# Laying x into PSUM with identity matmuls ahead of the attention mixing, and a rewritten softmax chain

**Profile.** The page is one execution under the profiler, slowest core; times in us unless marked ns, Lnnn a source line. Parts: engine busy times, 40 slices in busy tenths (PEclk is TensorE's granted clock), DMA queues, the critical chain, the costliest instruction groups (busy, mean ns, idle before and its releaser), DMA issues. The chain is left out here.

```text
span 442.0 us, 14000 instructions; the slowest of 8 cores (438.3 to 442.0 us)
## 1 busy us (share of the span) xinstructions
PE 373.5 (84%) x5074; PEld 332.9 (75%) x5074; DVE 287.2 (65%) x1304; ACT 193.6 (44%) x613; POOL 193.4 (44%) x410
## 2 busy tenths in 40 slices
PE   0559787559989999568999998589999968999996
PEld 0449686258979998368989997378988857889885
DVE  6826898664477656853476657867777745777774
ACT  1521556245565665345576664267117780111110
POOL 4112000024566677224445556245555534555763
PEclk9998799659999999659999999659999985999998
DMA  6576920025222200024222200000000000000011
GB/s 168 153 156 169 278 51 0 0 55 130 48 58 56 60 4 2 0 61 98 54 54 62 54 1 1 1 4 4 4 4 5 4 3 3 4 5 4 22 30 31
DMA packets 16341, 21.01 MB, mean 48 GB/s; under 512 B 9584, under 2 KB 10624, under 8 KB 16240
## 3 DMA queue, kind: packets, MB, share of 16 engines
q1 hardware_dynamic: 13824, 12.38, 12.7%
q0 software_dynamic: 2016, 6.96, 6.0%
q10 hardware_dynamic: 432, 0.78, 0.7%
HBM read 7.72 MB, written 0.79 MB: 19 GB/s over the span
## 5 line engine op out<-in xcount | busy, mean ns | idle before, releaser
L821 PE MATMUL bank<-fronts,w_part 112*128 112x32 bf16 x2298 | 112.0, 182 | 8.6 <-DVE fronts L1490 4.6
L597 POOL TENSOR_TENSOR below<-fronts 112x64 f32<-112x64 f32 x260 | 75.6, 291 | 76.2 <-DVE fronts L1471 55.3
L821 PEld LDWEIGHTS bank<-fronts,w_part 112*128 112x128 bf16 x2298 | 88.5, 98 | 24.3 <-issue 3.3
L844 PE MATMUL bank<-fronts,w_part 112*128 112x64 bf16 (+1 forms) x1155 | 81.8, 199 | 0.0
L1471 DVE TENSOR_TENSOR fronts<-bank,below 112x32 f32<-112x32 f32 x514 | 73.6, 182 | 6.8 <-PE bank L821 3.3
L734 PE MATMUL bank<-w_conv,taps 128*128 128x288 f32 x504 | 77.1, 299 | 0.1
L734 PEld LDWEIGHTS bank<-w_conv,taps 128*128 128x128 f32 x504 | 70.3, 188 | 1.1 <-issue 0.3
L844 PEld LDWEIGHTS bank<-fronts,w_part 112*128 112x128 bf16 x1155 | 53.8, 99 | 0.0
L523 POOL TENSOR_TENSOR qk_lo<-qk_now,qk_hi 128x384 fp32r<-128x384 f32 x30 | 31.4, 1051 | 48.6 <-ACT v_ring L1001 42.7
L861 PE MATMUL bank<-fronts,one_part 112*128 112x128 bf16 (+3 forms) x195 | 43.9, 232 | 0.8 <-ACTq L1089 0.5
L999 ACT CAST qk_hi<-bank 128x192 fp32r<-128x192 f32 x64 | 21.2, 331 | 48.5 <-PE bank L741 37.6
(11 more groups left out here) (189 smaller groups left out, 658.8 us busy)
## 6 DMA issues: line engine op xcount, KB each, us to landing
taps<-xm SPq DMA_DIRECT2D x19, 160.0 KB, 2.5
taps<-xh SPq DMA_DIRECT2D x31, 80.0 KB, 2.3
raw<-in_raw_small POOLq DMA_DIRECT2D x2, 720.0 KB, 6.8
raw<-in_taps POOLq DMA_DIRECT2D x2, 720.0 KB, 8.0
taps<-xm SPq DMA_DIRECT2D x21, 63.0 KB, 5.8
taps_c<-taps SPq DMA_DIRECT2D x30, 40.0 KB, 2.0
raw<-in_taps POOLq DMA_DIRECT2D x2, 576.0 KB, 8.0
taps_c<-taps SPq DMA_DIRECT2D x30, 36.0 KB, 2.0
```

Source lines behind the costliest of these rows:

```text
L597: pool.tensor_tensor(below[0:SPAN, s % BELOWS, at:, :], fronts[0:SPAN, s, at:2, 1:1 + U], upper(s, at, 2 - at)[:, :, 1:1 + U], ALU.subtrac ...
L821: mm = pe.matmul(out, w_part[part][0:SPAN, 3 * way + du, :], front[:, :, du:du + U], start=first and du == 0, stop=last and du == 2, skip_ ...
L844: pe.matmul(rest_out(m, part, len(piece)), w_part[order][0:SPAN, 3 * rest_way(run_, m, part) + du, :], front[:, :, du:du + U], start=order ...
```

**Old kernel.**

| what | us |
|---|---|
| median of 3 runs | 444.67 (444.4 to 446.17) |
| profiled execution, own time | 444.05 |
| profiled execution, span of the slowest core (core 5) | 442.0 |
| spans of the eight cores | 438.3 to 442.0 |
| mean granted TensorE clock of core 5 | 0.912 |
| TensorE busy in 74.0 to 80.5 us | 1.49 of 6.50 |
| VectorE, ScalarE busy in 74.0 to 80.5 us | 3.62, 3.56 of 6.50 |
| granted clock in 76 to 77, 77 to 78 us | 1.00, 0.94 |
| first matmul of the next convolution | 94.06 |

**Task.**

```python
q, k = _l2norm(q), _l2norm(k)                       # over the 4096 pixels
attn = jnp.einsum('bhdn,bhen->bhde', q, k) * SCALE  # 6 x 6 per head
attn = jax.nn.softmax(attn, axis=-1)
out = jnp.einsum('bhde,bhen->bhdn', attn, v)
out = conv1x1(out.reshape(b, c, h, w), w_proj)
x = x + out                                         # L0, then
x = x + L1(_gn(x)); x = x + L2(_gn(x)); x = x + L3(_gn(x))
```

**Change tried.** x of all four pairs is put into four PSUM banks by matmuls with the identity, three of them ahead of the projection and one behind it; the mixing matmuls accumulate onto them. ScalarE copies each sum back to x_rows, and makes the two halo rows. VectorE keeps the statistics. In the softmax, the gram is read from PSUM instead of from copies; the sign of the scores is turned, so that the row minimum serves as the bias of Exp (with scale -1), which also sums its rows; attn and mix_w are each written by one VectorE instruction.

```diff
-        ps_mix = [bank[6], bank[5]]
+        ps_mix = [bank[5], bank[2], bank[4], bank[6]]
@@ tensor
             pe.matmul(bank[0][0:C, 0:C], ones48[0:C, :], a2[0:C, :], start=True, stop=True).then_inc(att_pe, 1)
-            pe.wait_ge(att_dve, 2)
+            def keep_x(e):
+                if e == PAIRS - 1:
+                    pe.wait_ge(v_chan_ready, PAIRS)
+                pe.matmul(ps_mix[e][:, :], eye, x_pair(e), start=True, stop=False)
+
+            for e in range(PAIRS - 1):
+                keep_x(e)
+            pe.wait_ge(att_dve, 3)
             pe.matmul(bank[1][0:CQ, 0:HALF], flat(attn[0:C]), w_projT[0:C, :], start=True, stop=True).then_inc(att_pe, 1)
-            pe.wait_ge(att_act, 4)
+            keep_x(PAIRS - 1)
+            pe.wait_ge(mix_ready, 1)
             for e in range(PAIRS):
-                pe.wait_ge(v_chan_ready, e + 1)
-                wait(pe, mix_added, e - 1)
-                pe.matmul(ps_mix[e % 2][:, :], flat(mix_w[0:CQ]), v_chan[0:CQ, e, :], start=True, stop=True).then_inc(mixed, 1)
+                pe.matmul(ps_mix[e][:, :], flat(mix_w[0:CQ]), v_chan[0:CQ, e, :], start=False, stop=True).then_inc(mixed, 1)
@@ scalar
-            act.wait_ge(att_dve, 1)
-            act.activation(r2[0:C, :], r1[0:C, :], ACT.Sqrt, bias=zero[0:C, :], scale=1.0).then_inc(att_act, 1)
             act.wait_ge(att_pe, 1)
             act.activation(a3[0:C, :], bank[0][0:C, 0:C], ACT.Sqrt, bias=zero[0:C, :], scale=1.0).then_inc(att_act, 1)
+            act.wait_ge(att_dve, 2)
+            act.activation(r2[0:C, :], r1[0:C, :], ACT.Sqrt, bias=zero[0:C, :], scale=1.0).then_inc(att_act, 1)
+            act.wait_ge(att_act, 2)
             act.wait_ge(att_sub, 1)
-            act.activation(a2[0:C, :], a1[0:C, :], ACT.Exp, bias=zero[0:C, :], scale=1.0).then_inc(att_exp, 1)
-            act.wait_ge(att_pe, 2)
-            for b in range(2):
-                act.activation(mix_w[0:CQ, b, :], bank[1][0:CQ, 0:HALF], ACT.Identity, bias=zero[0:CQ, :], scale=selects[0:CQ, 3 + b:4 + b]).then_inc(att_act, 1)
+            act.activation(a2[0:C, :], a1[0:C, :], ACT.Exp, bias=r4[0:C, :], scale=-1.0, accum_out=r1[0:C, :]).then_inc(att_exp, 1)
+            for e in range(PAIRS):
+                act.wait_ge(mixed, e + 1)
+                act.copy(x_pair(e), ps_mix[e][:, :]).then_inc(mix_added, 1)
+            act.wait_ge(mix_added, PAIRS)
+            for slab in (1, SLABS - 2):
+                act.copy(*halo(slab)).then_inc(halo_done, 1)
@@ vector
             dve.wait_ge(gram_done, 1)
-            dve.tensor_copy(gram[0:C, 0:2, :], ps_gram[0:C, 0:2 * HALF].rearrange("p (a b) -> p a b", b=HALF)[:, :, 0:C])
-            dve.tensor_copy(gram[0:C, 2, :], ps_gram[HALF:HALF + C, HALF:HALF + C]).then_inc(gram_saved, 1)
-            dve.wait_ge(gram_saved, 1)
-            then_wait(dve.tensor_tensor(A1, gram[0:C, 0, :], eye[0:C, 0:C], ALU.mult))
-            then_wait(dve.tensor_reduce(R1, A1, AX_X, ALU.add))
-            dve.tensor_tensor(A2, gram[0:C, 2, :], eye[0:C, 0:C], ALU.mult).then_inc(att_dve, 1)
+            dve.tensor_tensor(A2, ps_gram[HALF:HALF + C, HALF:HALF + C], eye[HALF:HALF + C, HALF:HALF + C], ALU.mult).then_inc(att_dve, 1)
+            then_wait(dve.tensor_tensor(A1, ps_gram[0:C, 0:C], eye[0:C, 0:C], ALU.mult))
+            dve.tensor_reduce(R1, A1, AX_X, ALU.add).then_inc(att_dve, 1)
             dve.wait_ge(att_act, 1)
-            then_wait(dve.tensor_scalar(R2, R2, L2_EPS, None, ALU.max))
-            then_wait(dve.reciprocal(R3, R2))
-            dve.wait_ge(att_act, 2)
             then_wait(dve.tensor_scalar(A3, A3, L2_EPS, None, ALU.max))
             then_wait(dve.reciprocal(A1, A3))
-            then_wait(dve.scalar_tensor_tensor(out=A1, in0=A1, scalar=float(HD) ** -0.5, in1=gram[0:C, 1, :], op0=ALU.mult, op1=ALU.mult))
+            dve.wait_ge(att_act, 2)
+            then_wait(dve.tensor_scalar(R2, R2, L2_EPS, None, ALU.max))
+            dve.reciprocal(R3, R2).then_inc(dve_step, 1)
+            then_wait(dve.scalar_tensor_tensor(out=A1, in0=A1, scalar=-float(HD) ** -0.5, in1=ps_gram[0:C, HALF:HALF + C], op0=ALU.mult, op1=ALU.mult), 2)
             then_wait(dve.scalar_tensor_tensor(out=A1, in0=A1, scalar=R3, in1=head_mask[0:C, :], op0=ALU.mult, op1=ALU.add))
-            then_wait(dve.tensor_reduce(R4, A1, AX_X, ALU.max))
-            dve.tensor_scalar(A1, A1, R4, None, ALU.subtract).then_inc(att_sub, 1)
+            dve.tensor_reduce(R4, A1, AX_X, ALU.min).then_inc(att_sub, 1)
             dve.wait_ge(att_exp, 1)
-            then_wait(dve.tensor_reduce(R1, A2, AX_X, ALU.add))
             then_wait(dve.reciprocal(R2, R1))
-            for b in range(2):
-                ins = dve.tensor_scalar(attn[0:C, b, :], A2, R2, None, ALU.mult)
-            ins.then_inc(att_dve, 1)
+            dve.tensor_scalar(attn[0:C, :, :], A2.unsqueeze(1).broadcast_to([C, 2, C]), R2, None, ALU.mult).then_inc(att_dve, 1)
+            dve.wait_ge(att_pe, 2)
+            dve.tensor_tensor(mix_w[0:CQ, :, :], bank[1][0:CQ, 0:HALF].unsqueeze(1).broadcast_to([CQ, 2, HALF]),
+                              selects[0:CQ, 3:5].unsqueeze(2).broadcast_to([CQ, 2, HALF]), ALU.mult).then_inc(mix_ready, 1)
...
             for e in range(PAIRS):
-                dve.wait_ge(mixed, e + 1)
-                dve.tensor_tensor(x_pair(e), ps_mix[e % 2][:, :], x_pair(e), ALU.add).then_inc(mix_added, 1)
                 dve.wait_ge(mix_added, e + 1)
                 dve.bn_stats(x_stats[:, e, :], x_pair(e)).then_inc(x_stat, 1)
-                for slab in {0: [1], PAIRS - 1: [SLABS - 2]}.get(e, []):
-                    dve.tensor_copy(*halo(slab)).then_inc(halo_done, 1)
```

More of the change, by code:

```diff
@@ L84, in build @@
         fold_in = put("fold_in", 2, 3 * C)
-        gram = put("gram", 3, C)
         a1, a2, a3 = put("a1", C), put("a2", C), put("a3", C)
@@ L178, in build @@
         second_centre, second_rows = sem("second_centre"), sem("second_rows")
-        att_conv, att_half, att_evac, gram_done, gram_saved = sem("att_conv"), sem("att_half"), sem("att_evac"), sem("gram_done"), sem("gram_saved")
+        att_conv, att_half, att_evac, gram_done, mix_ready = sem("att_conv"), sem("att_half"), sem("att_evac"), sem("gram_done"), sem("mix_ready")
         att_dve, att_pe, att_act, att_sub, att_exp = sem("att_dve"), sem("att_pe"), sem("att_act"), sem("att_sub"), sem("att_exp")
@@ L1104, in _, with then_wait @@
             steps = [0]
-            def then_wait(ins):
-                steps[0] += 1
+            def then_wait(ins, n=1):
+                steps[0] += n
                 ins.then_inc(dve_step, 1)
@@ L1605, in _layout @@
     head = np.arange(C) // HD
-    head_mask = np.where(head[:, None] == head[None, :], 0.0, -1e30).astype(f)
+    head_mask = np.where(head[:, None] == head[None, :], 0.0, 1e30).astype(f)
     out["small48"] = np.concatenate([head_mask, w_projT], 1)
```

**After the run.** Change in run time: -0.66%.

The kernel takes 442.48 us (441.2 to 444.82, 15 runs) against 445.57 us of the kernel before in the same comparison (444.28 to 448.97, 15 runs). The ratio is 0.9934, 95% interval 0.9913 to 0.9956: 0.66% faster, or 2.9 us. Some executions take a few per cent longer, with a lower granted clock on the cores of one die: the ratios leave them out, the medians given with the experiments count them, and the profiled execution of one experiment (the kernel of before with idle TensorE time filled) is such a one, with a mean clock of 0.861 and 0.869 on its cores 0 and 1, though not in the stretch measured here.

A forecast was written before the change was run, and what follows sets the result against it. It took the stretch from last gram product to aggregate as unoverlapped, so savings come off the end. Aggregate 4.2 us earlier, norm perhaps 0.3, weighed against slower matmuls (gain 2.4): 3.8 us less, 440.9 us, range 439.2 to 442.9.

The forecast's parts named there:

- three matmuls fall into idle time and keep the clock up: TensorE during the softmax: three of four identity matmuls fill idle time from about 75.0 us, so mixing runs at full clock.
- a full-clock matmul takes 0.92 us: Mixing on TensorE: the eight passes take 3.7 us at full clock instead of 5.79, or 0.92 us a matmul.
- The 1.2 us that the forecast allowed for: TensorE's 512-column matmuls: if one takes 1.2 us at full clock, the gain is only 2.4 us; no chance given.
- the softmax gets 0.9 us shorter: Softmax: fewer copies, a subtraction, a reduction and a wait gone; attn ready near 78.15 us instead of 79.05.
- 0.6 us of copy and 0.7 of statistics follow the last matmul: End of the mixing: ScalarE's copy and VectorE's statistics follow the last matmul, so the aggregate starts near 84.5 us.
- the norm's small matmuls may gain 0.3 us: Norm behind the aggregate: its small matmuls may gain 0.3 us from the higher clock.
- The sum: Softmax, mixing, copy and statistics together: the aggregate starts near 84.5 us instead of 88.66, 4.2 us earlier.
- Half clock throughout: Slower side: eight matmuls at 1.84 us from 75.0, aggregate near 91.6, kernel about 447.6 us; slower given 0.05.

**Why the prediction was right on the whole, and where it missed.**

The forecast was 3.8 us less, within 439.2 to 442.9 us; 442.48 us was measured, 2.9 us less by the ratio 0.9934. The direction and the main mechanism held, and one term of the sum had the wrong sign. Times below are counted from VectorE's first read of the gram matrix in PSUM, as medians of eight cores; attn is the output of the softmax, and the aggregate is the first step of the next block's group norm, behind the last statistics.

**The main cause.** The stretch from attn to the aggregate got shorter, 6.32 us instead of 9.73, because identity matmuls in TensorE's idle time kept its clock at 1.00 for the mixing, and because the sum with x left VectorE for PSUM and ScalarE. Each alone gives less. Three such matmuls added to the kernel of before, with their results unused, moved the aggregate from 14.58 to 13.28 us, and then VectorE's alternation of adds and statistics was the limit. The new flow without the identity matmuls, so without x, had it at 13.94, with half clock for most of the mixing. The new mixing with the softmax of before has both, and put it at 11.16. Counted from attn, the matmuls alone take 1.30 us off the stretch, the new flow alone 0.97, and both together 3.42. What the four banks and the change of engine are worth each within the new flow was not separated. Doing the same identity matmuls behind the projection, after idle time, gave 16.54 us, and a kernel no faster than the one of before (ratio 1.0032, interval 0.9993 to 1.0071).

**That three matmuls fall into idle time and keep the clock up: right on five of eight cores.** There the granted clock was 1.00 through the mixing. On cores 0, 2 and 7 it fell to 0.50 during the fourth identity matmul or just after the mixing had begun, the eight passes took 4.95 to 5.29 us instead of 3.60, and the aggregate came at 13.19 us. The slowest core of the profiled execution is one of these: the slowest span fell by only 1.5 us, from 442.0 to 440.5, where the median of the eight spans fell by 2.7. Over 15 executions the kernel still gained 2.9 us, about what the median core gained up to the first convolution matmul (3.02 us), so how much the three cores cost the kernel's time isn't shown. The Trainium skill, page "TensorE: Matmul & The Clock Gate", section "Part 1: The HAM clock gate", says that throttled is the default state and that activity releases it; the trace agrees where the identity matmuls stood behind the projection, with 0.50 behind 4.62 us of idle time and 1.00 again during the matmuls that followed. On the three cores of the change, though, the clock fell while TensorE was fully busy, 0.9 to 1.6 us after an idle gap of 1.85 us had ended.

**That a full-clock matmul takes 0.92 us: nearly.** Eight passes, that is four matmuls, took 3.60 us, and starts are 0.43 us apart, 0.86 us a matmul; at half clock 0.85 us a pass. The 1.2 us that the forecast allowed for was not met.

**That the softmax gets 0.9 us shorter: the step that failed.** Attn came 0.33 us later. The forecast counted the instructions that go, and left ScalarE's table load out of the sum. That load, 1.28 us for Exp, had run before while VectorE worked; in the change Exp has two waits ahead of it, one of them became an instruction of its own ahead of the load, and so the load stood behind the row minimum. With one of the two waits taken out, attn was ready at 3.85 us, so that the instructions saved are worth 1.00 us, as estimated; the aggregate came at 10.16 us on all eight cores, and the kernel took 439.62 us. In the kernel of before a single wait stood ahead of Exp, and the load ran early; that a second wait moves it was the missing point. The Trainium skill, page "ScalarE: Activation LUTs", section "What ACT_TABLE_LOAD costs", puts the load at about 1283 ns, with which the 1.28 us agree, and a drain of about 1380 ns on top, which doesn't show here: Exp began 1.37 us after the end of the row minimum, all told.

**That 0.6 us of copy and 0.7 of statistics follow the last matmul: right.** 0.59 and 0.69 us, and 1.38 us in all from the last mixing matmul to the aggregate, where 1.4 was in the sum.

**That the norm's small matmuls may gain 0.3 us: right.** From the aggregate to the first convolution matmul it was 5.00 us instead of 5.40, 0.4 us less, as the clock was still 1.00 at their start on most cores.

**The sum, and some luck.** 4.2 us were forecast for the aggregate and 3.08 found. The softmax alone was off by 1.2 us; from attn to the aggregate the sum had 6.35 us, and 6.32 was measured. Without the exposed table load the gain would have been 4.42. The terms added up to 4.5 us with the norm, and 0.7 us were taken off for a slower matmul that did not come; this covered part of the softmax's miss. That 442.48 us lies within the range, 0.4 us from its slow end, is partly luck for that reason. Half clock throughout, the strongest way to the slower side that was named, came true on no core.

**What stays open.** Why just three of eight cores lose the clock. Up to the projection all eight do the same to 0.01 us, so the idle time alone doesn't tell them apart; the falls come at 6.15, 6.33 and 6.82 us in the change. By kernel, one profiled execution each, with TensorE's idle time ahead of the projection, and behind it up to the mixing where there was any:

| kernel | idle, us | cores on which the clock fell in this stretch |
|---|---|---|
| kernel of before | 3.40 and 0.79 | 8 of 8 |
| the change with the identity matmuls behind the projection | 4.62 | 8 of 8 |
| the change without them | 4.62 and 0.47 | 8 of 8 |
| the change | 1.85 | 3 of 8 |
| all four identity matmuls ahead of the projection | 1.00 and 0.38 | 3 of 8 |
| kernel of before with three matmuls added | 0.63 and 0.78 | 1 of 8 |
| the change with the old softmax | 0.63 | 0 of 8 |
| the change with the table load early | 0.52 | 0 of 8 |

The kernels with little idle time in all kept the clock, but that this is the cause is not shown: one execution each is too few, and the start of the mixing moved along with it. Moving the fourth identity matmul ahead took 0.47 us off the idle time and left the number of cores at three.

**What to carry to other kernels.**

When a chain of small operations leaves TensorE idle ahead of a burst of matmuls, move useful matmuls into the idle time: here four more of them made the burst end 2.4 us earlier than with none, since passes take 0.43 us instead of 0.85; but free the engine that empties the banks too; with VectorE still adding, the gain was 1.3 us. After rewriting ScalarE code that changes function, look in the timeline for what the table load stands behind: a second, redundant wait ahead of Exp cost 1.33 us here. Judge such a stretch on all cores, since the slowest one sets the time and need not show what the median does.

**What the runs showed of the hardware that was not expected.**

- The granted clock can fall while TensorE is fully busy: on core 7 after the change TensorE was busy 1.00 of each microsecond from 80 to 84 us, and the clock went from 1.00 in 80 to 81 to 0.50 in 82 to 83 us. TensorE had been idle for 1.85 us up to 79.55 us.
- Reading the gram directly from PSUM costs VectorE no more than from SBUF: 0.21 and 0.20 us for 48 x 48, against 0.20 us of the products before.
- The row sum that Exp makes on the side shows as a ScalarE instruction of its own of 0.19 us behind it; it replaces a VectorE reduction of 0.20 us. So this step of the rewrite moves work more than it removes it: from the start of Exp to the start of the reciprocal it is 0.46 us on core 7 after the change, and 0.60 us on core 5 before it.
